# Attention scores of four heads issued together in every second step instead of two heads in each step

**Profile.** How to read it: one execution, slowest core, us unless ns; L and a number is a source line. 1 busy time by engine, 2 the same in 40 slices (tenths; PEclk the granted TensorE clock), 3 DMA queues, 4 the chain that set the end, 5 groups by cost and what they waited for, 6 DMA issues and landing times. The chain is left out here.

```text
span 1769.1 us, 35409 instructions
## 1 busy us (share of the span) xinstructions
PE 1246.4 (70%) x10929; PEld 865.8 (49%) x10964; DVE 1176.1 (66%) x3034; ACT 820.6 (46%) x1985; POOL 697.1 (39%) x746
## 2 busy tenths in 40 slices
PE   3798989983588616777777855798989983578600
PEld 1465656663266404546464633465656562366400
DVE  4777777766655438878887854787777766655322
ACT  1465656552444315556564631565656562444200
POOL 1614141410277458273734001614141410377475
PEclk9899999995599958989898977898989996699855
DMA  4400000000043701010000000000000000143722
GB/s 110 171 2 2 2 1 2 1 2 24 18 99 99 70 24 30 8 26 10 24 12 12 2 0 1 1 2 2 1 1 2 1 2 24 28 98 100 63 52 65
DMA packets 59889, 52.93 MB, mean 30 GB/s; under 512 B 13426, under 2 KB 51956, under 8 KB 59764
## 3 DMA queue, kind: packets, MB, share of 16 engines
q0 software_dynamic: 10240, 20.99, 7.6%
q1 hardware_dynamic: 47588, 29.16, 5.6%
q10 hardware_dynamic: 1936, 1.07, 0.2%
HBM read 33.36 MB, written 15.73 MB: 28 GB/s over the span
## 5 line engine op out<-in xcount | busy, mean ns | idle before, releaser
L639 ACT ACTIVATE f_probs<-bank,f_neg_max 128x256 f32<-128x256 f32 (+1 forms) x512 | 200.0, 446 | 87.5 <-DVE f_neg_max L493 84.3
L584 POOL TENSOR_TENSOR f_y<-f_raw,f_scale 128x1024 f32<-128x1024 f32 x32 | 60.8, 1901 | 425.2 <-DVE f_scale L529 425.2
L1117 POOL DMA_INDIRECT f_tile_rows<-rows,f_tile_tokens x192 | 183.6, 956 | 51.6 <-issue 50.2
L493 DVE TENSOR_REDUCE f_neg_max<-bank 128x2 f32<-128x512 f32 (+1 forms) x256 | 156.9, 617 | 58.5 <-PE bank L762 58.5
L500 DVE TENSOR_TENSOR f_p_low<-bank,f_p_high 128x512 f16<-128x512 f32 (+1 forms) x256 | 157.7, 616 | 45.1 <-ACT f_p_high L654 45.0
L778 PE MATMUL bank<-const,f_probs 128*128 128x128 f32 x896 | 154.1, 292 | 18.7 <-ACT f_probs L639 18.0
L654 ACT ACTIVATE f_p_high<-bank 128x512 f16<-128x512 f32 (+1 forms) x256 | 140.3, 548 | 29.0 <-PE bank L778 26.5
L1201 DVE COPY f_tile_actT<-bank 128x128 f32<-128x128 f32 x192 | 55.9, 291 | 138.2 <-PE bank L1165 137.1
L797 PE MATMUL bank<-f_v_low,f_p_high 128*128 128x65 f16 x896 | 112.3, 198 | 40.7 <-DVE f_p_low L500 37.7
L1160 PE MATMUL bank<-w_up,f_tile_rowsT 128*128 x384 | 134.0, 432 | 0.0
L797 PEld LDWEIGHTS bank<-f_v_low,f_p_high 128*128 128x128 f16 x896 | 81.6, 97 | 99.0 <-DVE f_p_low L500 47.4
(11 more groups left out here) (298 smaller groups left out, 3745.6 us busy)
## 6 DMA issues: line engine op xcount, KB each, us to landing
expert_rows<-f_tile_y SPq DMA_DIRECT2D x192, 64.0 KB
w_up<-in_L_ffn_W_up SPq DMA_DIRECT2D x2, 2048.0 KB, 12.5
f_tile_rows<-rows,f_tile_tokens POOLq DMA_INDIRECT x192, 2.7
rows<-f_rms_rows SPq DMA_DIRECT2D x8, 256.0 KB, 2.6
l_own_a<-l_dup SPq DMA_DIRECT2D x16, 128.0 KB, 2.3
l_fetched_rows<-expert_rows,l_slots POOLq DMA_INDIRECT x64, 2.5
f_c_rows<-expert_rows,route_slot POOLq DMA_INDIRECT x64, 2.5
out_dram<-x SPq DMA_DIRECT2D x1, 1024.0 KB, 5.1
```

The source lines that it names most:

```text
L493: dve.tensor_reduce(at, scores[n % 4][:, 0:2 * w].rearrange("p (h k) -> p h k", h=2), AX.X, ALU.max, negate=True).then_inc(maxed, 1)
L639: last = act.activation(probs[:, n % 2, h, 0:w], scores[n % 4][:, h * w:(h + 1) * w], ACT.Exp, bias=neg[:, blk, col:col + 1])
L1117: pool.indirect_dma_start(out=rows[:, j, :], out_offset=None, in_=g.rows_dram, in_offset=bass.IndirectOffsetOnAxis(ap=idx[:, j:j + 1], axi ...
```

**Starting point.**

| | before |
|---|---|
| median of 3 runs | 1772.17 us (1769.44 to 1773.54) |
| the profiled execution | 1770.93 us |
| its span in the trace | 1769.1 us |
| PE busy | 1246.4 us (70%) |
| PEld busy | 865.8 us (49%) |
| DVE busy | 1176.1 us (66%) |
| ACT busy | 820.6 us (46%) |
| POOL busy | 697.1 us (39%) |

**Computes.**

```python
q, k = rope(q), rope(k)
s = q @ k.T + mask            # each query sees the 128 tokens before it and itself
m = s.max(-1)                 # (and the head's sink takes part in the softmax)
p = exp(s - m)
out = (p @ v) / (p.sum(-1) + exp(sink - m))
```

**Patch.** In each odd step one call computes all four heads of the next scores: the mask matmul is 512 columns wide for each bank (256 in block 0) instead of two of half the width, and the twelve matmuls of q with k follow in one run. Even steps have no scores. The burst stands where the scores stood, between the transposes and the products with v. The semaphore `scored` counts once for four heads instead of twice.

```diff
-                        dve.wait_ge(scored, b * NP + 2 * (n // 2) + 2)
+                        dve.wait_ge(scored, b * NM + n // 2 + 1)
...
-                    def score(m, h):
+                    def score(m):
                         blk, k = divmod(m, PAIRS // 2)
                         if blk == 0:
-                            pe.wait_ge(lowered, b * NCH + KCH + 2 * k + h + 1)
-                        if m < 2 and h == 0:
+                            pe.wait_ge(lowered, b * NCH + KCH + 2 * k + 2)
+                        if m < 2:
                             pe.wait_ge(roped_parts, b * NCH + NCH - 1 + m)
                         w = keys(blk)
                         mask = c.first if blk == 0 else c.band
                         banks = scores[2 * m % 4:2 * m % 4 + 2]
-                        cols = slice(h * w, (h + 1) * w)
                         for bank in banks:
-                            pe.matmul(bank[:, cols], ident_bf, mask[:, 0:w], start=True, stop=False)
-                        for i, (q, kk) in enumerate(((q_low, k_high), (q_high, k_low), (q_high, k_high))):
-                            for half, bank in enumerate(banks):
-                                rows = slice(half * DH, (half + 1) * DH)
-                                last = pe.matmul(bank[:, cols], q[rows, 2 * k + h, blk * P:(blk + 1) * P],
-                                                 kk[rows, k // 2, (blk + 1) * P - w:(blk + 1) * P], start=False, stop=i == 2)
+                            pe.matmul(bank[:, 0:2 * w], ident_bf, mask, start=True, stop=False)
+                        for h in range(2):
+                            for i, (q, kk) in enumerate(((q_low, k_high), (q_high, k_low), (q_high, k_high))):
+                                for half, bank in enumerate(banks):
+                                    rows = slice(half * DH, (half + 1) * DH)
+                                    last = pe.matmul(bank[:, h * w:(h + 1) * w], q[rows, 2 * k + h, blk * P:(blk + 1) * P],
+                                                     kk[rows, k // 2, (blk + 1) * P - w:(blk + 1) * P], start=False, stop=h == 1 and i == 2)
                         last.then_inc(scored, 1)
...
-                    for m in range(2):
-                        for h in range(2):
-                            score(m, h)
+                    score(0)
+                    score(1)
                     for n in range(NP + 1):
                         if n < NP:
                             turn(n)
-                        if n and n // 2 + 1 + n % 2 < NM:
-                            score(n // 2 + 1 + n % 2, 1 - n % 2)
+                        if n % 2 and n // 2 + 2 < NM:
+                            score(n // 2 + 2)
```

**Predicted.** TensorE was taken to set the attention stage's pace. Saving 0.31 us per two steps over sixteen bursts and eight stages gives 40 us at most; 0.7 of it, 27 us, gives 1745 us, between 1731 and 1766.

**Outcome.** New time over old: 0.9847, so faster.

| | before | changed |
|---|---|---|
| median | 1772.86 us (4 runs, 1769.44 to 1773.58) | 1744.89 us (4 runs, 1743.69 to 1746.63) |
| span of the profiled execution | 1769.1 us | 1741.9 us |
| PE busy | 1246.4 us | 1216.1 us |
| PEld busy | 865.8 us | 858.0 us |
| DVE / ACT busy | 1176.1 / 820.6 us | 1177.2 / 817.7 us |

The ratio is 0.9847, 95% interval 0.983 to 0.9864: 28.0 us less by the medians, 27.2 us by the spans.

A forecast was written before the change was run, and what follows sets the result against it.

The forecast's parts named there:

- ceiling of 40 us: Attention stages: 0.31 us less of TensorE time per two steps, over sixteen bursts and eight stages, gives 40 us at most.
- 0.7: Share of the 40 us at most that was expected to arrive across the attention stages: 27 us.
- Masks and scores of two steps in 1.41 us of burst: TensorE, attention steps: one burst costs 0.64 us for masks plus 0.77 for scores, 1.41 together, instead of 1.72.
- 0.31 us less in 3.20: TensorE, each two attention steps of 1.60 us: switching and the gap behind the scores once, not twice, saves 0.31 us.
- Sixteen bursts a stage: Each of eight attention stages, with 32 steps, was counted as having sixteen bursts that save time, 40 us at most.
- Some of the gain turns into waits on the other two engines: Attention stage: VectorE and ScalarE busy shares rise from 74% and 71% to about 82% and 79%, making TensorE wait.
- The scores end a step earlier, which loosens that chain: Attention stage: scores end a step earlier ahead of their maxima, loosening that chain; no size given.
- The way to a slower kernel: Products with v wait for ScalarE's rounding and VectorE's subtraction by over 0.31 us per two steps; 0.4 gives 1784 us.

**Why the prediction was right, and where its parts were not.**

The prediction was 1745 us, from a ceiling of 40 us (0.31 us of TensorE's own time in each pair of steps) of which 0.7 would arrive. Measured were 1744.89 us. The total is right, and so is the length of the burst; the split is not, and that it added up to the measured time is partly luck.

The main cause of the faster kernel is TensorE's own time in the attention stages. Computing four heads' scores together leaves one passage from the 128-row masks to the 64-row score matmuls, and back, in two steps instead of two. With the early order kept and the second passage put back, the kernel took 1760.71 us: 16 us of the 28 returned. That the saving isn't the width of the masks is shown by the kernel with the burst and half-width masks, 1743.93 us.

Not all of the 16 us are the passages' own time. In the trace of the kernel with the second passage the eight stages took 451.8 us against 430.5 in the changed kernel. Of these 21.3 us, 10.3 lie in blocks 1 to 3 of the four blocks of a stage, at full clock in both kernels, and are the passages'. The other 11.0 us lie in block 0, the first of the four, and they are not the passages' alone: TensorE spent 76.6 us of block 0 at 1.2 GHz there, against 57.0. The kernel with the burst and half-width masks, whose passages are those of the changed kernel, had such a long stretch too in some stages. Compared in stages where both kernels spent about the same time at 1.2 GHz, block 0 is 0.2 to 0.5 us longer with the second passage (12.59 us with 8.6 at 1.2 GHz against 12.36 with 9.3; 12.83 with 9.2 against 12.32 with 9.1), so 2 to 4 us in eight stages, an estimate. That makes 12 to 14 of the 26.7 us that the stages lost for the passages' own time. The rest of the 21.3 us is put down to the clock; whether more passages keep the clock down longer is not shown.

The second cause is the earlier order. In blocks 1 to 3 the kernel with early scores in two groups was 12.1 us faster than the kernel before, more than the passages' 10.3 us there. 7.1 of the 12.1 us are the scores of two heads, the last ones of a stage, that no longer have to be computed in the fifteenth pair of steps (3.46 us against 2.57); the same work stands in block 0 now, which took 6.7 us more in that kernel, part of it by the clock. So the order is worth 5.4 us in the stages of these traces, with the longer time at 1.2 GHz counted against it.

The Trainium skill, "TensorEngine Tiling (Array Packing)", section "Key Properties", says that changing the tiling mode drains TensorE. By that rule each change costs time of its own, and the trace agrees: the weight loads stand idle for 0.21 us at each change, on no other engine's account, four times in the two-group burst and twice in the burst with masks of the same width.

Point by point:

- "Masks and scores of two steps in 1.41 us of burst": measured 1.40, with 0.63 for the masks and 0.77 for the scores against 0.64 and 0.77 predicted. From odd to even transposes it took 2.13 us, where the predicted 1.41 us of burst and 0.35 of products behind 0.39 us of transposes make 2.15; from even to odd 0.84 us, where 0.74 was predicted.
- "0.31 us less in 3.20": mis-sized as a saving of passages, and from too short a pair. Against the same order with two groups the burst is 0.21 us shorter (1.61 to 1.40), since the two idle times of a second passage overlap in part with columns still being multiplied. And a step of 1.60 us was not the rule: the mean of the stage was 1.80 (55.7 us over 31), and the very next step took 1.86 us. That pair went from 3.46 us to 3.19 with the early order and to 2.97 with the passage saved as well.
- "Sixteen bursts a stage": two of the sixteen stand ahead of the first step, where they saved nothing: from one stage's last transposes to the next one's first it took 33.3 us (32.0 ahead of the last stage of a pass) in both kernels. The steps hold fourteen. 14 x 8 x 0.21 is 24 us, not 40; and in blocks 1 to 3 of a stage only six of ten pairs of steps had it. There the changed kernel is 1.26 us a stage shorter than the two-group one (41.76 against 43.02 us), which is six times 0.21.
- "Some of the gain turns into waits on the other two engines": shown for the other four pairs. The second pair of steps of blocks 2 and 3 took 3.97 and 3.88 us in the changed kernel and 3.96 and 3.89 with two groups, whatever TensorE's burst cost (3.95 and 3.89 in the kernel before); the first two pairs of block 1 took 3.31 and 3.57 us against 3.27 and 3.56. In one of them TensorE waited 0.99 us for VectorE's subtraction, which stood behind the denominators and an addition that VectorE does at the start of a block.
- "The scores end a step earlier, which loosens that chain": right in sign, and put at nothing in the sum. Alone it made the stages 5.4 us shorter (12.1 less in blocks 1 to 3, 6.7 more in block 0), though VectorE's wait for scores fell from 58.5 to 6.0 us. By the medians the early order alone is worth 9.7 us; 4.6 us of that kernel's shorter span lie outside the attention stages, and one trace for each kernel doesn't tell why.
- The way to a slower kernel, products held back until they wait for other engines, did not come in this place of the burst. It came when the burst was moved one step later: 1808.98 us, with VectorE's wait for scores at 93.1 us, against 58.5 before, and TensorE's weight loads ahead of the products waiting 66.4 us for VectorE's copy, up to 1.3 us at a time, against 10.2.

So the 0.7 stood for two errors that met: a ceiling of 40 us that should have been 24, and an order effect that was left at nothing; the share of the clock was in neither. The two parts also depend on each other. The same passages were saved with the burst one step later, and there the stages became 37 us longer than in the kernel before (457.2 to 494.6 us). Of the two places that were measured, the burst pays only in the one that makes the scores' second half a step earlier, not in the one that makes their first half a step later.

**What to carry to other kernels.**

Where TensorE sets the pace and alternates between matmuls of different row depth, gather those of one depth: here each passage there and back cost 0.21 us at full clock, and merging the instructions of one depth without saving a passage gave nothing. Place the longer burst so that all of it is done before its first user needs it, since gathering makes the first result as late as the last; one step too late turned 28 us of gain into 39 us of loss. A large entry in the table of waits on an engine that doesn't set the pace (58 us here) says little of what removing it will bring (5 us in the stages). And before a difference is put down to the change, compare how long TensorE ran at each clock in the same stretch: of the 21 us that the second passage seemed to cost in the traces, 11 lay in blocks where the clock differed too.

**What the runs showed of the hardware that was not expected.**

The first block of a stage runs in part at TensorE's lower level, and how long differs between kernels that do the same work, even with the same passages. The windows of 3 us from the first transposes of the third stage: length, busy us of PE, PEld, DVE, ACT, POOL, then the granted clock. Changed kernel, then the one with the scores early in two groups, then the one with half-width masks:

```profile
238.80:241.80 3.00, 3.00 (x26) 1.97 (x26) 1.77 (x4) 1.53 (x6) 0.00 (x0) 0.50 0.00 0
241.80:244.80 3.00, 2.53 (x39) 1.77 (x39) 2.76 (x9) 2.50 (x9) 0.00 (x0) 0.97 0.02 5
```

```profile
244.90:247.90 3.00, 3.00 (x27) 2.00 (x28) 1.77 (x4) 1.53 (x6) 0.00 (x0) 0.50 0.00 0
247.90:250.90 3.00, 2.76 (x26) 1.53 (x25) 2.37 (x7) 2.42 (x8) 0.00 (x0) 0.50 0.02 5
250.90:253.90 3.00, 3.00 (x28) 2.63 (x28) 1.52 (x4) 1.10 (x3) 0.00 (x0) 0.58 0.00 0
```

```profile
240.20:243.20 3.00, 2.98 (x28) 2.23 (x28) 1.72 (x4) 1.58 (x6) 0.00 (x0) 0.50 0.00 0
243.20:246.20 3.00, 2.53 (x30) 1.83 (x28) 2.46 (x8) 2.40 (x8) 0.00 (x0) 0.50 0.02 5
246.20:249.20 3.00, 3.00 (x24) 2.62 (x22) 1.47 (x4) 1.30 (x5) 0.00 (x0) 0.50 0.00 0
249.20:252.20 3.00, 3.00 (x44) 2.16 (x44) 2.22 (x8) 2.41 (x9) 0.00 (x0) 0.95 0.00 0
```

All three begin at a granted clock of 0.50 (1.2 GHz), after their weight loads had idled over 3 us ahead of the first transposes:

```profile
238.77 0.28 PEld L778 LDWEIGHTS bank<-const,f_probs 128*128 128x128 f32 x2 [3.55 <-issue]
244.86 0.29 PEld L779 LDWEIGHTS bank<-const,f_probs 128*128 128x128 f32 x2 [3.33 <-issue]
240.21 0.29 PEld L779 LDWEIGHTS bank<-const,f_probs 128*128 128x128 f32 x2 [3.53 <-issue]
```

In the changed kernel the clock is back at 1.00 (2.4 GHz) after 3.2 us, in the two-group kernel after 8.6 and with half-width masks after 9.3. The block took 10.35, 12.59 and 12.36 us. So the long stretch at 1.2 GHz comes without the second passage too, and most of the 2.24 us between the first two kernels goes with it: the third kernel, with the first one's passages, is within 0.23 us of the second. What decides how long the stretch is was not separated. In all four timed executions the two-group kernel had a mean granted clock of 0.848 to 0.852, against 0.852 to 0.857 in the changed kernel and 0.855 to 0.858 with half-width masks, so its lower clock is not that of one trace alone.
